# A linear mixer moved into one float32 stage beside the attention's projections, and one-hots moved to ScalarE

## The diff under test

The low one-hots of the edge counts are made on ScalarE as relu(1 - |i - lo|), eight Abs and one Relu a group. `turn1` also transposes xn into a kept tile, in float32. `stage_heads` becomes `stage_lin`: two tiles at a time it projects k and v of the mixer and gathers kv, then projects q, makes its features, multiplies by kv, normalises, projects out and adds to x; the attention's projections (the `beside` units) lie between the mixer's units of the second half. All of its products are single float32 matmuls. `turn2`, `qkvb`, `feat`, `turn3` and `mix_out` go. The last stage of the attention measures x. Cut to its core (`place`, `take`, `turn` and the like only order buffers):

```diff
+            dve.tensor_scalar(less_lo[:], lo[:], -1.0, None, ALU.mult).then_inc(lo_ready, 1)
...
@@ -226,7 +232,6 @@
                     dve.tensor_scalar(far_reg[:], acc[0:1, 2, 1, 0:1], 1.0, None, ALU.min).then_inc(flag_ready, 1)
                 for k in range(EG):
                     e = n * EG + k
-                    dve.tensor_scalar(oh_lo[:, n % OB, k, :], iota[:, 0:R], lo[:, e:e + 1], None, ALU.is_equal)
                     last = dve.tensor_scalar(oh_place[:, n % OB, k, :], iota[:], place[:, e:e + 1], None, ALU.is_equal)
                 last.then_inc(oh_made, 1)
...
                 pe.wait_ge(oh_made, n + 1)
+                pe.wait_ge(lo_made, n + 1)
...
@@ -313,6 +319,17 @@
 
         @block.scalar
         def _(act):
+            act.wait_ge(lo_ready, 1)
+            for n in range(G):
+                for k in range(EG):
+                    e = n * EG + k
+                    a = act.activation(gap[:, n % 2, k, :], iota[:, 0:R], ACT.Abs, bias=less_lo[:, e:e + 1])
+                a.then_inc(gap_made, 1)
+                if n >= OB:
+                    act.wait_ge(unit_done, n - OB + 1)
+                act.wait_ge(gap_made, n + 1)
+                act.activation(oh_lo[:, n % OB], gap[:, n % 2], ACT.Relu, scale=-1.0, bias=1.0).then_inc(lo_made, 1)
+                act.wait_ge(lo_made, n + 1)
...
-def stage_turn(nc, c, name, x_dram, norms, out_dram, gain, bias, fm):
...
         @block.tensor
         def _(pe):
             for t in range(T):
+                pe.wait_ge(normed, t + 1)
+                if t >= 4:
+                    pe.wait_ge(xT_ready, t - 3)
+                for k in range(K):
+                    p = pe.transpose(xp[:, t % 4, k, 0:R], xn[:, t, rows(k, 128)], c["ident"][0:R, 0:R])
+                p.then_inc(x_turned, 1)
...
+                if n == 0:
+                    for t in range(T):
+                        act.wait_ge(x_turned, t + 1)
+                        act.activation(xT[:, :, rows(t)], xp[:, t % 4, :, 0:R], ACT.Copy).then_inc(xT_ready, 1)
             act.wait_ge(gb_in, 32)
...
-def stage_heads(nc, c, fm, wq, wk, wv, bq, bk, bv, q_, k_, v_, at_dram, AT):
...
+def stage_lin(nc, c, fm, wq, wk, wv, bq, bk, bv, q_, k_, v1, at_dram, at, x, w_mix, b_mix, ln_g, ln_b, w_out, b_out):
...
+        pair = lambda b: (2 * b, 2 * b + 1)
+        units_q = [("hq", m, ch) for m in range(K) for ch in range(NCH)]
+        units_k = [("hk", m, ch) for m in range(K) for ch in range(NCH)]
+        units_v = [("hv", t, 0) for t in range(T)]
+        side = units_q + units_k + [None] + units_v
+        beside = [side[5 * b:5 * b + 5] for b in range(B + 2)]
...
+            def project(u, w):
+                kind, t, _ = u
+                a = take(u)
+                pe.wait_ge(w_in[kind[1:]] if kind[0] == "h" else w_in[kind], 16)
+                for k in range(K):
+                    p = pe.matmul(a[0:R, :], (fm if kind == "hv" else xT)[:, k, rows(t)], w[:, k, :],
+                                  start=(k == 0), stop=(k == K - 1))
+                p.then_inc(done, 1)
...
+            def gather_kv(t):
+                pe.wait_ge(f_ready, 2 * (t + 1))
...
+                for h in range(H):
+                    p = pe.matmul(op[:, h // 4, (h % 4) * VX:(h % 4 + 1) * VX], f[:, t % 2, h].rearrange("p i c -> p (i c)"),
+                                  vx[:, t % VR, h * VX:(h + 1) * VX], start=(t == 0 and h % 4 == 0),
+                                  stop=(t == T - 1 and h % 4 == 3), skip_group_check=True)
+                p.then_inc(kv_done, 1)
...
+            def mix(t):
+                pe.wait_ge(kv_ready, 1)
+                pe.wait_ge(qT_ready, 2 * (t + 1))
+                if t:
+                    pe.wait_ge(o_ready, t)
+                for h in range(H):
+                    p = pe.matmul(op[0:R, h // 4, (h % 4) * VX:(h % 4 + 1) * VX], qT[:, h, :], kv[:, h, :],
+                                  start=True, stop=True)
+                p.then_inc(o_done, 1)
...
+            for j in range(B + 1):
+                if j < B:
+                    for t in pair(j):
+                        project(("mk", t, 0), w_mk)
+                if j:
+                    for t in pair(j - 1):
+                        project(("mv", t, 0), w_mv)
+                if j >= 2:
+                    for t in pair(j - 2):
+                        gather_kv(t)
+            for b in range(B + 2):
+                if b < B:
+                    for t in pair(b):
+                        project(("mq", t, 0), w_mq)
+                aside(b, 0)
+                aside(b, 1)
+                aside(b, 2)
+                if b == 0:
+                    for t in pair(B - 1):
+                        gather_kv(t)
+                if 1 <= b <= B:
+                    turn(2 * b - 2)
+                aside(b, 3)
+                if 1 <= b <= B:
+                    mix(2 * b - 2)
+                    turn(2 * b - 1)
+                    mix(2 * b - 1)
+                if b >= 2:
+                    for t in pair(b - 2):
+                        turn_ln(b - 2, t)
+                aside(b, 4)
+                if b >= 2:
+                    for t in pair(b - 2):
+                        project_out(t)
...
+            def square(n, kind):
+                if n >= 2:
+                    act.wait_ge(f_ready, 4 * (n - 1))
+                for i, t in enumerate(pair(n % B)):
+                    act.wait_ge(used, place[kind, t, 0] + 1)
+                    act.activation(mag[:, n % 2, i, :], raw[:, i, :], ACT.Square).then_inc(squared, 1)
+
+            def angles(n):
+                for i in range(2):
+                    e = 2 * n + i
+                    if e >= 2:
+                        act.wait_ge(f_ready, 2 * (e - 1))
+                    act.activation(cs[:, i, 0, :], th[:, i, :], ACT.Sin, bias=half_pi[:], scale=-PI / 4).then_inc(cos_sin, 1)
+                    act.activation(cs[:, i, 1, :], th[:, i, :], ACT.Sin, scale=PI / 4).then_inc(cos_sin, 1)
+
+            def norm_root(n):
+                act.wait_ge(summed, 2 * (n + 1))
+                act.activation(root[:], ss[:], ACT.Sqrt).then_inc(rooted, 1)
+
+            def tanh(n):
+                for i in range(2):
+                    act.wait_ge(unit_ready, 2 * n + i + 1)
+                    act.activation(th[:, i, :], th[:, i, :], ACT.Tanh, scale=ALPHA).then_inc(tanhed, 1)
+
+            for n in range(B):
+                square(n, "mk")
+                norm_root(n)
+                tanh(n)
+                act.wait_ge(tanhed, 2 * (n + 1))
+                angles(n)
+            act.wait_ge(bqk_in, 64)
+            for b in range(B + 2):
+                n = B + b
+                if b < B:
+                    square(n, "mq")
+                    norm_root(n)
+                if b >= 2:
+                    act.wait_ge(l_moments, b - 1)
+                    act.activation(l_root[:], l_var[:], ACT.Sqrt).then_inc(l_rooted, 1)
+                if b < B:
+                    act.wait_ge(normal, b + 1)
+                    act.activation(power[:], nrm[:], ACT.Tanh).then_inc(power_tanhed, 1)
+                    tanh(n)
+                    for i in range(2):
+                        act.wait_ge(square_ready, 2 * b + i + 1)
+                        act.activation(mag[:, n % 2, i, :], mag[:, n % 2, i, :], ACT.Ln).then_inc(logged, 1)
+                    for i in range(2):
+                        act.wait_ge(scaled, 2 * b + i + 1)
+                        act.activation(mag[:, n % 2, i, :], mag[:, n % 2, i, :], ACT.Exp).then_inc(exped, 1)
+                    act.wait_ge(tanhed, 2 * (n + 1))
+                    angles(n)
+                if b >= 2:
+                    for t in pair(b - 2):
+                        act.wait_ge(ln_turned, t + 1)
+                        if t >= 2:
+                            act.wait_ge(done, place["out", t - 2, 0] + 1)
+                        for k in range(K):
+                            a = act.activation(lnT[:, t % 2, k, :], tp[:, turn_place[t, 2] % 2, k, 0:R], ACT.Identity,
+                                               bias=gb[:, 1, k:k + 1], scale=gb[:, 0, k:k + 1])
+                        a.then_inc(lnT_ready, 1)
...
+            for n in range(2 * B):
+                for i in range(2):
+                    e = 2 * n + i
+                    if n < B:
+                        pool.wait_ge(k3_ready, e + 1)
+                    else:
+                        pool.wait_ge(exped, e - T + 1)
+                    if 2 <= e < T + 2:
+                        pool.wait_ge(kv_done, e - 1)
+                    if e >= T + 2:
+                        pool.wait_ge(turned, 2 * (e - T - 1))
+                    for j in range(2):
+                        pool.wait_ge(cos_sin, 2 * e + j + 1)
+                        pool.tensor_tensor(f[:, i, :, j, :], heads(mag[:, n % 2, i, :]), heads(cs[:, i, j, :]), ALU.mult)\
...
+            def sums(n):
+                for i in range(2):
```

(200 more changed lines are left out.)

602 lines of the change are left out of this document (192 added, 410 removed).

## What the kernel has to compute

```python
def _L1_mix_ref(x, qkv_w, qkv_b, ln_g, ln_b, out_w, out_b):      # 8 heads of 64, ALPHA = 20
    q, k, v = map(to_heads, jnp.split(x @ qkv_w + qkv_b, 3, axis=-1))
    q_norm, k_norm = norms of q and k over the 64 values of a head
    dq = jnp.tanh(q / q_norm * ALPHA) * (math.pi / 4)
    dk = jnp.tanh(k / k_norm * ALPHA) * (math.pi / 4)
    k3 = jnp.abs(k) ** 3
    kf = concatenate([k3 * jnp.cos(dk), k3 * jnp.sin(dk)], axis=-1)
    q_t = ((q / q_norm) ** 2) ** (1.5 * (0.5 + jnp.tanh(q_norm)))
    qf = concatenate([q_t * jnp.cos(dq), q_t * jnp.sin(dq)], axis=-1)
    z = 1.0 / (einsum('bhnf,bhmf->bhnm', qf, mean of kf over the rows) + 1e-06)
    kv = einsum('bhnf,bhnd->bhfd', kf * N ** -0.5, v * N ** -0.5)
    out = einsum('bhnf,bhfd->bhnd', qf, kv) * z
    return (normalised(out of all heads) * ln_g + ln_b) @ out_w + out_b
...
xn = _layernorm(x, axis=-1)
x = x + _L1_gnn_ref(xn, src, dst, ...) + _L1_mix_ref(xn[None], ...)[0]
```

## Where the time went without the edit

| what | value |
|---|---|
| time, median of 3 runs | 3233.68 us (3210.01 to 3235.34) |
| profiled execution: its own time, its span | 3223.28 us, 3222.0 us |
| granted TensorE clock, mean of the span | 0.834 |
| TensorE matmul busy | 2370.2 us (74%) |
| VectorE busy | 1639.1 us (51%) |
| ScalarE busy | 871.4 us (27%) |
| GpSimd busy | 305.9 us (9%) |
| DMA | 292.25 MB, mean 91 GB/s |

### Its profile

The page is one execution under the profiler, slowest core; times in us unless marked ns, Lnnn a source line. Parts: engine busy times, 40 slices in busy tenths (PEclk is TensorE's granted clock), DMA queues, the critical chain, the costliest instruction groups (busy, mean ns, idle before and its releaser), DMA issues. The chain is left out here.

```text
span 3222.0 us, 29319 instructions
## 1 busy us (share of the span) xinstructions
PE 2370.2 (74%) x9722; PEld 1750.7 (54%) x9723; DVE 1639.1 (51%) x2865; ACT 871.4 (27%) x1250; POOL 305.9 (9%) x305
## 2 busy tenths in 40 slices
PE   2847564777999999569999826999958381946574
PEld 2737353455787877557888713444424271845352
DVE  4258537995121212456666543377746338645353
ACT  1122220002222222145555511144311003511261
POOL 3010011000000000011111130000000004400132
PEclk9975787887999999679999957999988595556786
DMA  3100472005213110166665653000020200011475
GB/s 104 44 27 1 141 269 84 1 1 177 87 59 111 56 59 33 33 228 206 206 219 196 221 156 114 0 0 1 1 71 0 81 0 0 14 51 44 132 232 168
DMA packets 189644, 292.25 MB, mean 91 GB/s; under 512 B 18322, under 2 KB 104588, under 8 KB 189279
## 3 DMA queue, kind: packets, MB, share of 16 engines
q1 hardware_dynamic: 174569, 254.73, 23.4%
q0 software_dynamic: 14960, 36.03, 3.5%
HBM read 218.26 MB, written 72.44 MB: 90 GB/s over the span
## 5 line engine op out<-in xcount | busy, mean ns | idle before, releaser
L1199 PE MATMUL gnn_gp<-gnn_z,gnn_ab 125*125 125x512 f32 x1200 | 283.8, 396 | 0.0
L1199 PEld LDWEIGHTS gnn_gp<-gnn_z,gnn_ab 125*125 125x125 f32 x1200 | 221.4, 186 | 54.8
L1893 DVE TENSOR_TENSOR experts_w<-experts_raw,experts_w 128x2048 fp32r<-128x2048 f32 x71 | 162.8, 2293 | 115.4 <-ACT experts_w L1834 115.4
L330 PE MATMUL experts_hp<-experts_w,experts_fm 128*128 128x512 f32 x440 | 182.8, 416 | 38.3 <-DVE experts_fm L1899 20.0
L2348 PE MATMUL attend_o<-attend_e,v 125*128 125x416 f32 (+1 forms) x480 | 186.5, 527 | 15.0 <-DVE attend_e L2403 7.6
L1284 DVE SCALAR_TENSOR_TENSOR x_sum<-gnn_gp,gnn_rdeg,x_sum 125x512 f32<-125x512 f32 x60 | 45.1, 751 | 287.7 <-PE gnn_gp L1199 287.7
L286 PE MATMUL adj_acc<-adj_oh_place,adj_oh_lo 125*125 125x400 bf16 x640 | 145.9, 393 | 52.9 <-DVE adj_oh_place L230 52.9
L331 PE MATMUL experts_hp<-experts_w,experts_fm 128*128 128x512 f32 x440 | 177.7, 404 | 0.0
L332 PE MATMUL experts_hp<-experts_w,experts_fm 128*128 128x512 f32 x440 | 177.2, 403 | 0.0
L330 PE MATMUL gnn_wp<-gnn_wc,gnn_hT 128*125 128x512 f32 x360 | 145.2, 403 | 18.5 <-DMA gnn_wc<-wc_dram 13.7
L1834 ACT ACTIVATE experts_w<-experts_raw 128x2048 fp32r<-128x2048 f32 x71 | 135.8, 1912 | 72.5 <-DMA experts_raw<-L_ffn_w 72.5
(11 more groups left out here) (521 smaller groups left out, 5082.1 us busy)
## 6 DMA issues: line engine op xcount, KB each, us to landing
experts_raw<-L_ffn_w SPq DMA_DIRECT2D x225, 512.0 KB, 5.1
gnn_wc<-wc_dram SPq DMA_DIRECT2D x18, 1024.0 KB, 8.5
y<-experts_y POOLq DMA_DIRECT2D x25, 512.0 KB, 7.0
wc_dram<-fuse_wo SPq DMA_DIRECT2D x24, 512.0 KB, 2.9
fuse_ws_raw<-L_gnn_W_self SPq DMA_DIRECT2D x9, 1024.0 KB, 15.8
y<-gnn_nought SPq DMA_DIRECT2D x5, 1536.0 KB, 12.1
wc_dram<-fuse_ws SPq DMA_DIRECT2D x6, 1024.0 KB
gnn_hT<-ht_dram SPq DMA_DIRECT2D x10, 500.0 KB, 8.9
```

Source lines behind the costliest of these rows:

```text
L330: pe.matmul(out, wh, xh, start=first, stop=False)
L1199: p = pe.matmul(gp[:, g % GB, :], ab[:, g % AB, st, :], z[:, part, st, :], start=(st == 0 and part == 0), stop=(st == T - 1 and part == 1))
L1893: d = dve.tensor_tensor(w13[:, w, 1], raw13[:, b], w13[:, w, 0].bitcast(F32), ALU.subtract)
```

## Forecast, written ahead of the run

The prediction took the stages to run one after another, the merged stage being TensorE's work near 300 us plus 65 of waits. Sum: 3233.7 - 440 + 254 + 9 - 36 = 3021 us, between 2955 and 3095.

## Timing with the edit

New time over old: 0.9233, so faster.

| | before | after |
|---|---|---|
| median | 3234.51 us (4 runs, 3210.01 to 3243.20) | 2982.47 us (4 runs, 2978.76 to 2987.74) |
| ratio | | 0.9233, 95% interval 0.918 to 0.9286 |
| profiled execution, its span | 3223.28 us, 3222.0 us | 2985.5 us, 2984.2 us |

What follows compares the result with a forecast made beforehand.

Steps and rivals of the forecast that it cites:

- About 440 us of mixer stages end with nothing beside them: Old mixer, first `turn2` copy to last `mix_out` statistics, with some 3 us of loading ahead: about 440 us go.
- The merged stage takes 365 us: TensorE's work near 300, waits 65: Attention's projection stage, 111 us before, takes in the mixer: 365 us, 254 more than before.
- the gathers, mixes and transposes: Merged stage, TensorE: some 440 records, 93 us at the low clock or about 55 us nearer full clock.
- the 40 units of 512 columns: Merged stage, float32 projections q, k, v and out: about 3.4 us each, 138 us in all.
- the guess of 65: Merged stage: 65 us of waits added, each pair of tiles being a chain over four engines with function table changes.
- Counting saves 36 us, as ScalarE needs about 4.0 us a group: Edge counting: 4.9 us a group falls to near 4.0, about VectorE's rest; 40 x 0.9 = 36 us saved.
- its own waits: Counting, ScalarE: waits included with eight Abs and one Relu to give near 4.0 us a group; no separate size given.
- Elsewhere +9 us: Outside the merged stage: statistics and ten transposes cost about 9 us.
- It would be slower if the chain starved TensorE and the clock fell to 0.51 for the whole stage, some 600 us: Merged stage, slower case: about 3260 us in all; slower by over 1% was given 0.02.

## Review

### Why the prediction was right

The change makes the kernel 252 us faster, 3234.5 to 2982.5 us, where 3021 us were predicted and 2955 to 3095 given as the range. The main cause is that TensorE waits far less: the linear mixer, before a row of phases each of which waited for the whole of the last, now lies tile by tile in one stage, with the attention's projections between its units. TensorE's idle time in the heads and mixer stages together fell from 194 to 38 us, its work only from 362 to 318.

Three kernels size the parts. With the counting alone put back the kernel takes 3031.2 us, so the counting is worth 49 us and the mixer 204. With the projections moved behind the mixer's units it takes 3043.1 us, so their place is worth 61 us: in the traces 40 of TensorE's idle time and 14 of longer matmuls at a lower clock, with a granted clock of 0.73 in the q half (the mixer's part from the projection of q on) without them and 0.89 with them. With the old phases kept, but every triple product cut to one and the splits taken out, the kernel of before takes 3175.3 us, 59 us less. What is left, 204 - 61 - 59 = about 84 us, is the merging of the phases tile by tile, without `turn2` and `turn3` and their trips through memory; it is a difference, measured by no kernel of its own, and it holds if the parts add. The traces say that it is waiting: from the old phases in single products to the merged stage with the projections behind, TensorE's idle time in the heads and mixer stages falls from 164 to 77 us and its work only from 336 to 332. How much of it were the trips through memory and how much the other phases' waits for each other stays open: no run separates them, and `turn2` and `turn3` alone, which read the rows back and transpose them, took 28 + 56 us there with TensorE busy for 20.

Point by point:

- *About 440 us of mixer stages end with nothing beside them.* Held: 446 us by the trace.
- *The merged stage takes 365 us: TensorE's work near 300, waits 65.* Measured 356, of which 318 work and 38 waits. Work was set 18 us too low, waits 27 us too high, so that the stage came out within 9 us is in part luck. Of the work, the gathers, mixes and transposes took 70 us where 55 were taken, and the 40 units of 512 columns about 148 where 138 were. The waits were a guess at a chain over four engines laid open in each pair. The trace shows that chain: with the projections behind, TensorE stands still for 9.7 us ahead of the first mix of a pair, since VectorE copies the turned tile only after the power of the next pair's norms. With projections between, the same gap is 2.2 us. With the projections moved out, the stage of 409 us has 77 us of waits in place of 38: the guess of 65 took too little off for what fills the chain's gaps.
- *Counting saves 36 us, as ScalarE needs about 4.0 us a group.* This is the step that failed most: it saved 49 to 50. ScalarE needs 3.53 us a group, eight Abs in 2.42 us and a Relu of 1.04, and VectorE, with 3.60 us, sets the pace. The 0.3 to 0.39 us for one Abs was read rightly at its lower end, but then "its own waits" were added, to 4.0 us, and a row of eight has nearly none. The Trainium skill, "ScalarE: Activation LUTs", section "What ACT_TABLE_LOAD costs", gives 280 ns + 0.833 ns an element for an activation with a bias column, and an overlap of 93 ns back to back; for 125 columns that is an estimate of 384 ns alone and 291 in a row. The trace agrees: 387 ns on average over the 320 Abs, and 2.42 / 8 = 0.30 us in a row.
- *Elsewhere +9 us.* About +4 by the trace: +5 in the attention's last stage for the ten statistics and -1 in `turn1`.
- *It would be slower if the chain starved TensorE and the clock fell to 0.51 for the whole stage, some 600 us.* It did not, and no run came near it: even with the projections taken out of the chain's gaps the q half ran at 0.73, the stage took 409 us and the whole was 61 us longer.

The terms' misses, 13 + 9 + 6 + 5 = 33 us, all lie on one side and make most of the 252 - 213 = 39.

How far the stage is TensorE's now: with half of each projection's products left out, 47 us of TensorE's busy time in the q half, the kernel takes 2956.0 us, 26 less, and the q half 35 less in the trace; there a quarter of what was taken away turned into waits. Both TensorE's stream and the pair's chain bound that part.

### What to carry to other kernels

Where a stage is a chain over several engines and another is a plain stream of matmuls, sum TensorE's idle time in both: laying the stream between the chain's links can win back most of it (here 40 of 59 us, and a clock of 0.89 in place of 0.73), and that may be worth more than the work one saves in the chain (here 61 us for the place of the projections alone, against 59 for two thirds of the mixer's products and all splits). Where work moves from a full engine to an empty one, price both engines' new groups from rows of instructions that run in a row, with no waits added, and take the longer. Where a wait shows no releaser, look at the program order of the engine that feeds it: a copy that is ready may stand behind a wait for something else.

### What was not expected of the hardware

While GpSimd added a bias to ten tiles of 125x512, VectorE's operations on 125x16 took 1.19 us instead of 0.17, and two products of 125x512 took 3.37 instead of 1.29; with the adds left out all are short again at this place, and TensorE's wait behind them falls from 8.21 to 0.69 us. Not all were stretched: a sum along 125x512 and a reciprocal of 125x16, with one input each, took 1.28 (for two) and 0.25 us with the adds and without them. The Trainium skill, "SBUF — State Buffer", section "Who interferes with whom", has the rule: a VectorE instruction with two inputs in SBUF contends with a GpSimd instruction that reads SBUF, through a read interface that they share. The trace agrees for the operations with two inputs. The scalar operation on 125x16 has one input and was stretched as much, 0.17 to 1.19; by the page that needs a mode with two ports, and no run here shows which mode it had.

ScalarE changes its function table five times for each pair of q tiles, and a change takes 1.28 us. Its timeline in the kernel after:

```profile
2089.55 1.28 ACT L2466 ACT_TABLE_LOAD   x1
2090.84 1.15 ACT L2466 ACTIVATE lin_mag<-lin_mag 125x512 f32<-125x512 f32 x2
2092.01 1.28 ACT L2469 ACT_TABLE_LOAD   x1
```

The next activation starts 1.29 us after the load does. The Trainium skill, "ScalarE: Activation LUTs", section "What ACT_TABLE_LOAD costs", gives 1283 ns for the load, which these rows show, and 1380 ns more for a drain, which they do not.
